# Macaron layer: the keys' first projection ahead of the decay logits, and the state copy on ScalarE

## The edit

k0 is first in level 0 of turns 0 to 2, and g0 and g1 follow it; g0 writes bank 5 in place of bank 6. The state copy of tails of the whole turn (turns 0 to 2) is done by ScalarE, behind its other work of level 1; the last turn's halved tail keeps VectorE's copy.

```diff
-FIRST = [(["g0"], ["g1"], ["k0"]), (["k1"], [], ["q0"]), (["gt0"], ["q1"], []), (["gt1"], ["v0"], ["vt0"]),
+FIRST = [(["k0"], ["g0"], ["g1"]), (["k1"], [], ["q0"]), (["gt0"], ["q1"], []), (["gt1"], ["v0"], ["vt0"]),
...
-SCHEDULE = [(["kt0", "g0"], ["g1"], ["k0"]), (["k1"], [], ["q0"]), ([], ["q1"], []), ([], ["v0"], ["vt0"]),
+SCHEDULE = [(["kt0", "k0"], ["g0"], ["g1"]), (["k1"], [], ["q0"]), ([], ["q1"], []), ([], ["v0"], ["vt0"]),
...
-ITEM_BANK = {"kt0": 5, "g0": 6, "g1": 5, "k0": 6, "k1": 5, "q0": 6, "q1": 5, "v0": 6, "vt0": 5, "vt1": 5, "v1": 6,
+ITEM_BANK = {"kt0": 5, "g0": 5, "g1": 5, "k0": 6, "k1": 5, "q0": 6, "q1": 5, "v0": 6, "vt0": 5, "vt1": 5, "v1": 6,
...
                 if s == 0:
                     act.wait_ge(S["u0_full"], n)
                     nc.scalar.copy(chunk[:, hs, 0, :], bank).then_inc(S["u0_ev"], 1)
+                if s == 1 and g is None:
+                    act.wait_ge(S["s_full"], n)
+                    nc.scalar.copy(state[:, hs], bank).then_inc(S["s_ev"], 1)
...
-                if s == 1:
+                if s == 1 and g is not None:
                     dve.wait_ge(S["s_full"], n)
                     V.tensor_copy(state[:, hs], bank).then_inc(S["s_ev"], 1)
```

## What the kernel has to compute

```python
q = _l2norm(_short_conv(x @ Wq, conv_q)); k = _l2norm(_short_conv(x @ Wk, conv_k)); v = _short_conv(x @ Wv, conv_v)
g = -jnp.exp(A_log)[:, None] * jax.nn.softplus(x @ Wf1 @ Wf2 + dt_bias)   # decay, per head and channel
def step(S, inp):                     # over the tokens, 16 heads, S is 128 x 128
    q_t, k_t, v_t, ge_t, b_t = inp
    S = S * ge_t[..., None]
    kv = jnp.einsum('bhk,bhkv->bhv', k_t, S)
    upd = (v_t - kv) * b_t[..., None]
    S = S + jnp.einsum('bhk,bhv->bhkv', k_t, upd)
    return (S, jnp.einsum('bhk,bhkv->bhv', q_t, S) * scale)
```

## Where the time went without the edit

| | us |
|---|---|
| median of 3 runs | 368.28 (367.71 to 369.45) |
| the profiled execution's own time | 369.2 |
| its span on the slowest core | 367.3 (cores 363.6 to 367.3) |
| PE busy | 338.7 (92%) |
| DVE busy | 252.9 (69%) |
| ACT busy | 181.4 (49%) |
| POOL busy | 158.3 (43%) |
| chain that ended last | PE 72%, DVE 12%, ACT 9%, issue 4%, POOL 2% |

### Its profile

The page is one execution under the profiler, slowest core; times in us unless marked ns, Lnnn a source line. Parts: engine busy times, 40 slices in busy tenths (PEclk is TensorE's granted clock), DMA queues, the critical chain, the costliest instruction groups (busy, mean ns, idle before and its releaser), DMA issues.

```text
span 367.3 us, 6340 instructions; the slowest of 8 cores (363.6 to 367.3 us)
## 1 busy us (share of the span) xinstructions
PE 338.7 (92%) x2121; PEld 298.7 (81%) x2121; DVE 252.9 (69%) x688; ACT 181.4 (49%) x380; POOL 158.3 (43%) x291
## 2 busy tenths in 40 slices
PE   6998999999997998889999999899988999899996
PEld 5787888888867887778889689787787988789995
DVE  3665454534598998978899697998777563554643
ACT  2331221111588468765759767597741863333110
POOL 8611121000005975737768349575299554003000
PEclk9999999999998999999999999999999999989999
DMA  6999997200025101322100510000101399100000
GB/s 174 301 283 314 321 275 199 83 0 1 3 45 155 30 0 38 91 104 62 26 3 2 172 59 0 3 0 3 57 1 59 96 298 265 39 2 0 2 2 14
DMA packets 13679, 32.87 MB, mean 89 GB/s; under 512 B 3408, under 2 KB 7248, under 8 KB 12112
## 3 DMA queue, kind: packets, MB, share of 16 engines
q1 hardware_dynamic: 13648, 32.47, 30.2%
HBM read 32.34 MB, written 0.13 MB: 88 GB/s over the span
## 4 chain that ended last, share of the span: by engine, by line
PE 72%; DVE 12%; ACT 9%; issue 4%; POOL 2%; DVEq 0%; POOLq 0%; ACTq 0%
PE pb L1655 9%; PE pb L1744 8%; PE pb L1890 7%; PE pb L1775 6%; PE pb L1657 4%; PE pb L1759 4%; PE pb L1573 3%; PE pb L1681 3%; PE pb L1680 3%; PE pb L1642 2%; DVE arena L1359 2%; PE pb L1918 2%; DVE arena L1426 2%; ACT arena L787 2%; PE pb L1667 2%
## 5 line engine op out<-in xcount | busy, mean ns | idle before, releaser
L647 POOL TENSOR_TENSOR arena<-arena 128x256 f32<-128x256 f32 x56 | 40.0, 735 | 47.2 <-ACT arena L915 28.9
L1426 DVE SCALAR_TENSOR_TENSOR arena<-pb,arena 128x255 f32<-128x255 f32 (+2 forms) x144 | 50.7, 423 | 7.3 <-ACT arena L854 7.3
L1744 PE MATMUL pb<-arena 128*128 128x192 f32 x224 | 47.4, 337 | 0.8 <-POOL arena L626 0.8
L623 POOL TENSOR_TENSOR arena<-arena 128x256 f32<-128x256 f32 x56 | 38.9, 695 | 16.4 <-PE pb L1744 16.4
L1655 PE MATMUL pb<-arena 128*128 128x256 f32 (+1 forms) x192 | 39.5, 328 | 1.1 <-DVE arena L1138 1.1
L1890 PE MATMUL pb<-xnT,arena 128*128 128x256 f32 (+1 forms) x192 | 38.3, 345 | 0.6 <-ACT xnT L706 0.6
L1744 PEld LDWEIGHTS pb<-arena 128*128 128x128 f32 x224 | 36.4, 193 | 2.5 <-POOL arena L626 2.0
L1775 PE MATMUL pb<-arena 128*128 128x128 f32 x192 | 32.5, 288 | 5.9 <-ACT arena L787 5.7
L1775 PEld LDWEIGHTS pb<-arena 128*128 128x128 f32 x192 | 26.9, 190 | 12.6 <-ACT arena L787 10.3
L1890 PEld LDWEIGHTS pb<-xnT,arena 128*128 128x128 f32 x192 | 31.6, 190 | 3.6 <-ACT xnT L706 0.9
L1655 PEld LDWEIGHTS pb<-arena 128*128 128x128 f32 x192 | 30.9, 191 | 4.2 <-issue 1.5
(11 more groups left out here) (223 smaller groups left out, 739.9 us busy)
## 6 DMA issues: line engine op xcount, KB each, us to landing
arena<-expert_w SPq DMA_DIRECT2D x12, 1088.0 KB, 18.9
arena<-head_w SPq DMA_DIRECT2D x4, 1536.0 KB, 8.9
arena<-expert_scale SPq DMA_DIRECT2D x12, 320.0 KB, 14.9
arena<-gate_w SPq DMA_DIRECT2D x4, 514.0 KB, 4.0
arena<-out_w SPq DMA_DIRECT2D x4, 512.5 KB, 4.7
arena<-route_w SPq DMA_DIRECT2D x12, 144.0 KB, 13.4
arena<-head_w SPq DMA_DIRECT2D x4, 256.0 KB, 4.0
shw<-shared_gu SPq DMA_DIRECT2D x1, 704.0 KB, 6.8
```

The source lines that it names most:

```text
L623: nc.gpsimd.tensor_tensor(k2[:, :, 0:2 * nb], k2[:, :, 0:2 * nb], first.unsqueeze(3).broadcast_to([P, 2, 2 * nb, m]), ALU.mult).then_inc(S ...
L647: nc.gpsimd.tensor_tensor(r2, r2, by.unsqueeze(3).broadcast_to([P, QH, nb, m]), ALU.mult).then_inc(S["kr_scaled"], 1)
L1426: V.scalar_tensor_tensor(out=whole, in0=shifted_in, scalar=small[:, hp, h, 4 * z + i:4 * z + i + 1], in1=whole, op0=ALU.mult, op1=ALU.add) ...
L1744: last = MM(bank[:, hh].rearrange("p z (n m) -> p z n m", m=m), krp[l % 2][:, h, :], later, start=True, stop=True)
```

## A guess before measuring

TensorE was taken to bound the four turns. Terms of 2 x (0.30 - 0.34) + 0.15 + 0 gave about 0.1 us, so 368.4 us, no change; range 366.8 to 370.1 us.

## On the chip

The edit cost 0.51% of the run time.

| | before | after |
|---|---|---|
| median, us (13 runs each) | 369.04 | 370.75 |
| ratio after to before, 95% interval | | 1.0051 (1.0038 to 1.0064) |
| profiled execution's own time, us | 369.2 | 371.4 |
| its slowest core's span, us | 367.3 (core 3) | 369.4 (core 1) |
| turn 1 and turn 2, us each, all cores | 49.25 to 49.29 | 49.91 to 49.93 |

What follows compares the result with a forecast made beforehand.

Steps and rivals of the forecast that it cites:

- Where the cost arises: Bank 5 in a turn: g1 may start 0.94 us after g0, and k1 0.94 us after g1, behind ScalarE's evacuations.
- That is 0.3 us a turn: Added TensorE waiting at bank 5: about 0.26 us before g1 and 0.03 us before k1.
- 0.34 us a turn: Saving: k0 swallows two weight-load waits of 0.17 us, for GpSimd's L626 and ScalarE's copy of kt0.
- The state copy off the path on either engine: VectorE loses 0.68 us of copy beside TensorE's q1, off the chain; ScalarE's 1.03 us idle takes it; gain 0.
- The strongest way to slower: ScalarE late at both bank-5 handovers: 3 x 0.84 - 0.34 = 2.2 us, 370.5 us; slower had chance 0.2.
- the main sum: Whole kernel: 2 x (0.30 - 0.34) + 0.15 + 0 = about 0.1 us; evacuations mostly covered by decayed and product.
- the forecast's 0.15 us: Turn 0: VectorE's level-1 masks start perhaps 0.1 to 0.2 us later, entered in the sum as 0.15 us.

## Afterwards

### Why the prediction was wrong

It forecast no change, 368.4 us with 370.1 us as the upper end, and the kernel came out at 370.75 us, 0.5% slower. Part of that distance is the starting point: the forecast was added to a median of three runs, 368.28 us, and over 13 runs the kernel before had 369.04 us. The change itself, forecast at 0.1 us, was 1.7 us between the medians. The main cause of the loss: after the change three items in a row, the decay logits g0 and g1 and the second keys' projection k1, write PSUM bank 5, and TensorE waits twice a turn until ScalarE has read it out. Moving g1 alone to bank 7, with order and copy as changed, took each of turns 1 and 2 from 49.91 to 49.11 us; the kernel before had 49.28 us. In what follows `product`, `growth` and `decayed` are TensorE's groups of matmuls in a level of the inversion, k0 is the first keys' projection, and a group's time on the chain of waits counts from the end of the group or wait ahead of it.

- **Where the cost arises: right.** The prediction named both handovers of the bank, g0 to g1 and g1 to k1. With the new order and bank alone, the state copy left on VectorE, a turn took 49.91 us, the full loss.
- **"That is 0.3 us a turn": the step that failed.** It counted how long TensorE would stand: 0.26 us ahead of g1 and 0.03 us ahead of k1. The trace has 0.23 us (on the chain of waits, 224.49 against 224.26 back to back) and 0.02 us, so the waits were well forecast. But the sum took an item to cost the same after a wait as without one. On the chain g1's four matmuls took 1.13 us where g0's took 0.88, and k1's eight took 1.99 where k0's took 1.73: a restart costs 0.25 us each time. About 0.15 us of it is lost overlap with the group ahead, 0.1 us a longer group of its own, whose weight load starts together with its first matmul and not ahead of it. The trace of the kernel before had this price already: the growth of level 2, behind a wait for ScalarE, took 0.71 us, and that of level 1, with no wait, 0.45 us. With g0 or g1 moved to another bank the handovers measured 0.51 and 0.29 us, 0.80 us a turn in place of 0.29. The Trainium skill says in "TensorE: Matmul & The Clock Gate", under "Step-by-step: what each phase is for", that TensorE's queue pulls weight loads ahead of matmuls in flight, if the row groups do not conflict or the load goes to the background weight buffer. The trace agrees where no wait intervenes: the product's load starts 0.21 us ahead of its matmul.
- **"0.34 us a turn" saved by k0 ahead of two waits: twice what was measured.** It added two waits of 0.17 us that the rows show for the weight loads of the first decayed and of g1. A weight load runs ahead of the matmuls, so part of its idle time costs them nothing: on the chain before, that decayed took 0.71 us where the next one took 0.68, and g1 took 0.99 where g0 took 0.86, which is 0.16 us in all. With both bank waits removed the turn came out 49.28 - 49.11 = 0.17 us under the one before; that is what putting k0 first really saves.
- **The state copy off the path on either engine: right.** The copy on ScalarE alone gave turns of 49.25 to 49.30 us and a ratio of 0.9998, so VectorE's 0.68 us shortened no turn. The copy did not lie beside the second queries' projection q1, as the prediction read it, but mostly beside level 2's decayed (233.44 to 234.10 us on the chain, the copy 233.36 to 234.04).
- **The strongest way to slower.** It reached 370.5 us through a ScalarE that comes late and waits of the whole 0.84 us in three turns, and its sum takes the 0.34 us off once, where two turns save it. The size was close, which is luck, as the way was another: ScalarE stood idle before g0's evacuation, the evacuation was mostly covered, as the main sum said, and the rest was the slower restart, in turns 1 and 2. The start of the first tail varies by over 2 us between cores in either kernel, so for turn 0 neither a loss nor a gain of a tenth can be read there, and the forecast's 0.15 us for it stays open.

The terms with their measured sizes give 2 x (0.80 - 0.17) = 1.26 us, against the 2 x 0.64 us lost in the turns. The medians lie 1.7 us apart, and the interval of the ratio runs from 1.4 to 2.4 us. What stays open is the 0.1 to 1.1 us between. A candidate is in the last stage, which the change doesn't touch. The slowest core sets the time, and in the stretch from 320 to 330 us some cores are granted TensorE's full clock throughout and others are not. Busy time by stretch, after the change, cores 3 and 7 (PE, PEld, DVE, ACT, POOL, granted clock, DMA share, GB/s):

```profile
core 3: us, PE busy (x) PEld busy (x) DVE busy (x) ACT busy (x) POOL busy (x), PEclk, DMA share, GB/s
310.00:320.00 10.00, 9.37 (x70) 8.49 (x69) 5.53 (x14) 2.60 (x9) 0.00 (x0) 1.00 0.46 121
320.00:330.00 10.00, 8.46 (x51) 7.24 (x51) 4.93 (x25) 3.71 (x11) 0.56 (x1) 0.83 0.01 2
```

```profile
310.00:320.00 10.00, 9.53 (x70) 8.66 (x70) 5.36 (x13) 2.77 (x9) 0.00 (x0) 1.00 0.43 120
320.00:330.00 10.00, 7.96 (x59) 6.89 (x60) 6.23 (x30) 3.97 (x12) 0.56 (x1) 1.00 0.01 2
```

Core 7 began the last turn's tail 0.2 us after core 3 and ended 1.4 us before it (367.3 and 368.7 us). The mean of 0.83 means that core 3 spent part of the stretch at the lower of the two levels, 1.2 GHz against 2.4. In the profiled execution before, four of eight cores showed 0.83 there; after, five showed 0.83 or 0.84; with the order and bank alone seven; with the copy alone two; with g0 in bank 7 five; with g1 in bank 7 none. In all six kernels the cores that showed it took 59.9 to 60.2 us from the first matmul of the last turn's tail to the end, and the others 58.5 to 58.6 us. The ratio of the kernel with g1 in bank 7, 0.9964, is also further under 1 than the 0.34 us of its turns explains. So a longer stretch of turns may bring more cores to the lower clock, but that is one execution of each kernel, and no run tests it.

### What to carry to other kernels

Before items are reordered, write the list of destination banks in the new order and look for neighbours: a bank used twice in a row can expose its evacuation, and a third bank that is free at that point may turn a loss into a gain (49.91 to 49.11 us a turn here, with 49.28 before). Price a semaphore wait of TensorE in a dense stream as the time it stands plus a restart, about 0.25 us here, even where it stands for only 0.02 us. The price can be read before the change, from a group that waits and one of the same kind that does not. Idle time in the weight-load row is not idle time of the matmuls: two such waits of 0.17 us were worth 0.17 us together, which is what the longer pieces on the chain had shown.

### What the runs showed of the hardware

A wait satisfied just as the previous matmuls end is not free: with g1's evacuation ending there, k1's eight matmuls took 1.99 us on the chain, and 1.73 us with no such wait, though TensorE stood idle for only 0.02 us. The same extra of about 0.25 us was measured for g1 (1.13 against 0.88 us) and, in the kernel before, for the growth (0.71 against 0.45 us). A stretch at the lower granted clock in the last stage cost a core about 1.5 us, and which cores had one differed from kernel to kernel (none to seven of eight). Apart from that, the eight cores ran the turns alike to 0.05 us in each kernel, so that a change of 0.1 us in a stage can be read from one profiled execution, while 13 runs of each kernel leave an interval of 1 us on the whole.
